# Loading the first pair's values during the gathering, in four pieces, into the second pair's space

**Profile.** One profiled execution on the slowest core, in us unless ns is written; L12 is line 12 of the kernel. 1 busy time (PEld: TensorE's weight loads), 2 busy tenths in 40 slices (PEclk: granted clock), 3 DMA queues, 4 the chain that ended last, 5 costly groups with the idle time before them and its releaser, 6 DMA issues.

```text
span 533.2 us, 18423 instructions; the slowest of 8 cores (527.6 to 533.2 us)
## 1 busy us (share of the span) xinstructions
PE 481.4 (90%) x7451; PEld 385.4 (72%) x7451; DVE 479.1 (90%) x607; ACT 417.2 (78%) x541; POOL 39.9 (7%) x46
## 2 busy tenths in 40 slices
PE   5799889999999998776979999999999999999991
PEld 5799889999999998766626666566666656556561
DVE  3765999999999996999689899998999989999996
ACT  4685879999999899998458788778887788756560
POOL 2000000000000000000010012020212103020200
PEclk9899999999999999797999999999999999999997
DMA  8978543010010240048404026140372206000002
GB/s 255 320 214 257 184 160 101 4 22 23 3 22 4 59 124 21 2 100 221 160 1 151 10 68 185 69 160 1 90 228 73 89 4 157 2 1 2 2 1 79
DMA packets 8802, 48.37 MB, mean 91 GB/s; under 512 B 1288, under 2 KB 1288, under 8 KB 5648
## 3 DMA queue, kind: packets, MB, share of 16 engines
q1 hardware_dynamic: 8720, 47.21, 29.3%
HBM read 37.75 MB, written 1.06 MB: 73 GB/s over the span
## 4 chain that ended last, share of the span: by engine, by line
PE 58%; DVE 20%; issue 10%; ACT 7%; DMA 2%; DVEq 1%; POOLq 0%; POOL 0%; SPq 0%; ACTq 0%
PE bank L602 13%; PE bank L628 9%; PE bank L717 8%; PE bank L742 7%; PE bank L635 6%; PE bank L721 6%; DVE mask_space L1313 5%; PE bank L702 5%; ACT mask_space L973 4%; PE bank L746 3%; ACT mask_space L895 2%; DVE mask_space L1306 2%; DVE x_hi_space L1248 2%; DVE mask_space L1129 1%; DVE mask_space L1136 1%
## 5 line engine op out<-in xcount | busy, mean ns | idle before, releaser
L973 ACT ACTIVATE mask_space<-bank,shift 128x1024 f32<-128x1024 f32 x128 | 135.8, 1111 | 58.6 <-PE bank L721 57.7
L1313 DVE TENSOR_TENSOR mask_space<-mask_space 128x1024 f16<-128x1024 f32 x128 | 157.5, 1271 | 11.7 <-ACT mask_space L973 6.0
L895 ACT ACTIVATE mask_space<-src_space,dst_up 128x512 fp8e4<-128x512 f32 x224 | 141.1, 714 | 0.0
L635 PE MATMUL bank<-mask_space 128*128 128x65 f16 x1408 | 121.9, 198 | 7.6 <-issue 3.7
L628 PE MATMUL bank<-mask_space 128*128 128x130 f16 x1344 | 110.4, 222 | 10.7 <-DVE mask_space L1136 6.0
L742 PE MATMUL bank<-x_hi_space,mask_space 128*128 128x129 f16 x1024 | 98.5, 220 | 3.6 <-DVE mask_space L1313 3.4
L742 PEld LDWEIGHTS bank<-x_hi_space,mask_space 128*128 128x128 bf16 x1024 | 90.5, 97 | 12.0 <-issue 4.7
L746 PE MATMUL bank<-x_hi_space,mask_space 128*128 128x65 f16 x1024 | 96.6, 192 | 0.0
L602 PE MATMUL bank<-w_space,x_hi_space 128*128 128x128 f16 (+1 forms) x1024 | 92.8, 223 | 3.7 <-issue 1.8
L635 PEld LDWEIGHTS bank<-mask_space 128*128 128x128 fp8e4 x1408 | 88.9, 100 | 8.6 <-issue 8.5
L746 PEld LDWEIGHTS bank<-x_hi_space,mask_space 128*128 128x128 f16 x1024 | 89.8, 98 | 7.3
(11 more groups left out here) (141 smaller groups left out, 544.7 us busy)
## 6 DMA issues: line engine op xcount, KB each, us to landing
mask_space<-in_xT SPq DMA_DIRECT2D x8, 1024.0 KB, 8.9
hp_space<-in_x2T SPq DMA_DIRECT2D x4, 2048.0 KB, 10.9
hp_space<-in_v SPq DMA_DIRECT2D x4, 2048.0 KB, 9.1
adj_space<-in_adjT SPq DMA_DIRECT2D x5, 1024.0 KB, 6.2
x_lo_space<-x_lo_space SPq DMA_DIRECT2D x16, 256.0 KB, 4.6
mask_space<-x_lo_space SPq DMA_DIRECT2D x16, 256.0 KB, 3.9
X<-in_adjT SPq DMA_DIRECT2D x3, 1024.0 KB, 7.3
src_space<-src_scratch SPq DMA_DIRECT2D x8, 256.0 KB, 5.1
```

What stands on the lines that cost most here:

```text
L635: last = nc.tensor.matmul(to[:, at : at + F1], rows, both[:, o, :], start=(first and o == 0), stop=(m == UNITS - 1), skip_group_check=True,)
L895: last = act.activation(steps[:, n % STEPS, t * IB : (t + 1) * IB], src_bc[:, h % 2, :], ACT.Relu, bias=dst_up[:, jt, h : h + 1], scale=ST ...
L973: act.activation(E[:, G % RING, :], psS[G % 2], ACT.Exp, bias=shift[:, h : h + 1], scale=SCALE).then_inc(e_ready, 1)
L1313: nc.vector.tensor_tensor(plo[:, G % RING, :], E[:, G % RING, :], Ehi[:, G % RING, :], ALU.subtract).then_inc(plo_done, 1)
```

**Starting point.**

| what | value |
| --- | --- |
| timed runs before | 533.41 and 551.13 us, median 542.27 |
| profiled execution | 534.79 us; span of its slowest core 533.2 us |
| cores of that execution | 527.6 to 533.2 us |
| TensorE matmul busy | 481.4 us (90%) |
| VectorE busy | 479.1 us (90%) |
| ScalarE busy | 417.2 us (78%) |
| chain that ended last | PE 58%, DVE 20%, issue 10%, ACT 7%, DMA 2% |
| VectorE's last negative mask of the gathering | from 251.96 us, 0.68 us long, the next instruction at 252.57 |
| first pair's values | issued at 236.75 us |
| second pair's keys, values | issued at 259.28 and at 285.85 us |
| a load of values, issue to landing | 8.6 to 13.3 us, median 9.1 |

**Computes.**

```python
# layer 0: graph attention, H = 8 heads, F = 64
hp = einsum('nd,hdf->hnf', x, W)
e = leaky_relu((hp @ a_src)[:, :, None] + (hp @ a_dst)[:, None, :], 0.2)
att = softmax(where(adj > 0, e, -9e15))
x = layernorm(x + elu(concat_heads(att @ hp)))
# layer 1: masked attention, 8 heads of 64
s = einsum('hnd,hmd->hnm', heads(x) * 64**-0.5, heads(x2))
x = layernorm(x + concat_heads(softmax(where(adj > 0, s, -9e15)) @ heads(v)))
```

**Modification.** The first pair's values get a space of their own, `v_first`, where the split values of the second pair will stand later. They are loaded in four pieces of 8 tiles, each after a unit of the gathering (45, 47, 49, 51), ahead of the stacking of the keys in the queue. `v_s` is then free for the second pair's values, whose load waits no longer for the first pair's split. The ones beside the second pair's values are written after the first pair's low parts. VectorE's row statistics over the first seven heads come ahead of its two no-edge tile operations, and the second of those goes behind the last statistics.

```diff
@@ -197,6 +197,7 @@
         k_s = view(hp_space, 0, F32, N)
         v_s = view(hp_space, N * 4, F32, NT, P)
         vs = view(x_hi_space, 0, F16, 2, 2, NT, VW)
+        v_first = view(x_hi_space, 2 * NT * VW * 2, F32, NT, P)
         ksq = view(w_space, 0, BF16, 2, PW)
         qT = view(w_space, 2 * PW * 2, F16, 2, 2 * IB).rearrange("p i (k n) -> p i k n", k=2)
         qq = view(src_space, 0, F16, SUB, 2, 3 * F).rearrange("p s h (k f) -> p s h k f", k=3)
@@ -336,6 +337,7 @@
         q_ps = sem("q_ps")
         qT_ready = sem("qT_ready")
         k_in = sem("k_in")
+        v_first_in = sem("v_first_in")
         v_in = sem("v_in")
         k_hi = sem("k_hi")
         k_lo = sem("k_lo")
@@ -406,6 +408,9 @@
 
             return adjT[:].rearrange("p (k g) n -> p k g n", k=2)[:, :, g, :]
 
+        def values(c):
+            return v_s if c else v_first
+
         def no_edges(g):
             return mT[:, :, g // 4, (0, 0, 1, 2)[g % 4], :]
 
@@ -414,6 +419,7 @@
 
 
         K_FIRST = {48 + 2 * i: i for i in range(PIECES)}
+        V_FIRST = [45 + 2 * i for i in range(PIECES)]
 
         KEY_LOW_AT, VALUE_LOW_AT = (16, 19, 20, 22), (26, 28, 31)
         LAST = H - 1
@@ -466,8 +472,15 @@
                         sp.wait_ge(gat_done, MU)
                     sp.dma_start(k_s, x2_v[c]).then_inc(k_in, 16)
 
+                def load_first_v(i):
+
+                    sp.wait_ge(hp_ps, QUARTERS * BLOCKS)
+                    sp.wait_ge(gat_done, V_FIRST[i])
+                    tiles = slice(i * PT, (i + 1) * PT)
+                    sp.dma_start(v_first[:, tiles], v[0][:, tiles]).then_inc(v_first_in, 16)
+
                 def load_v(c):
-                    if c == 0:
+                    if c == 1:
 
                         sp.wait_ge(tw_made, UCH)
                     else:
@@ -515,9 +528,10 @@
                 load_k(0)
                 load_src(6)
                 load_src(7)
-                stack_keys(0, 0)
-                load_v(0)
-                stack_keys(0, 1)
+                for i in range(PIECES):
+                    load_first_v(i)
+                for k in range(2):
+                    stack_keys(0, k)
                 for c in range(1, PAIRS):
                     load_k(c)
                     load_v(c)
@@ -561,8 +575,8 @@
                     rows = slice(e * F, (e + 1) * F)
                     nc.gpsimd.tensor_copy(a_steps[rows, :, e : e + H + 1 : H], a_sb[rows]).then_inc(a_laid, 1)
 
-                hold(tw_made, UCH)
-                nc.gpsimd.memset(vs[:, :, :, :, F:F1], 1.0).then_inc(v_ones, 1)
+                hold(hp_ps, QUARTERS * BLOCKS)
+                nc.gpsimd.memset(vs[:, 0, :, :, F:F1], 1.0).then_inc(v_ones, 1)
 
                 hold(norm_var, 1)
                 nc.gpsimd.tensor_tensor(rstd[:], rstd[:], mhalf[:], ALU.pow).then_inc(norm_root, 1)
@@ -572,6 +586,8 @@
                     nc.gpsimd.tensor_tensor(qk[:], qk[:], phalf[:], ALU.pow).then_inc(qk_root, 1)
 
                 bound_root(0)
+                hold(v_lo, PIECES)
+                nc.gpsimd.memset(vs[:, 1, :, :, F:F1], 1.0).then_inc(v_ones, 1)
                 for h in range(LAST):
                     if h % 2 == 1 and h // 2 + 1 < PAIRS:
                         bound_root(h // 2 + 1)
@@ -932,12 +948,15 @@
 
                 def value_part(c, i):
                     tiles = slice(i % 2 * NT // 2, (i % 2 + 1) * NT // 2)
-                    return vs[:, c % 2, i // 2, tiles, :], v_s[:, tiles, i // 2 * F : (i // 2 + 1) * F]
+                    return vs[:, c % 2, i // 2, tiles, :], values(c)[:, tiles, i // 2 * F : (i // 2 + 1) * F]
 
                 def value_high(c, i):
-                    act.wait_ge(v_in, c * 16 + 16)
                     if c == 0:
-                        act.wait_ge(v_ones, 1)
+                        act.wait_ge(v_first_in, PIECES * 16)
+                    else:
+                        act.wait_ge(v_in, c * 16)
+                    if c < 2:
+                        act.wait_ge(v_ones, c + 1)
                     need(act, pv_done, (c - 1) * 2 * GROUPS)
                     to, src = value_part(c, i)
                     act.activation(to[:, :, 0:F], src, ACT.Copy).then_inc(v_hi, 1)
@@ -1246,7 +1265,7 @@
                     tiles = slice(i % 2 * NT // 2, (i % 2 + 1) * NT // 2)
                     to = vs[:, c % 2, i // 2, tiles, :]
                     nc.vector.tensor_tensor(
-                        to[:, :, F1 : F1 + F], v_s[:, tiles, i // 2 * F : (i // 2 + 1) * F], to[:, :, 0:F], ALU.subtract
+                        to[:, :, F1 : F1 + F], values(c)[:, tiles, i // 2 * F : (i // 2 + 1) * F], to[:, :, 0:F], ALU.subtract
                     ).then_inc(v_lo, 1)
 
                 def query_low(c):
@@ -1435,10 +1454,9 @@
                     ).then_inc(mT_made, 1)
 
 
-                tiles_without(0, 0)
-                tiles_without(1, 2)
                 dve.wait_ge(x1_part, 2 * LAST)
                 most_stats()
+                tiles_without(0, 0)
                 dve.wait_ge(gat_done, MU)
                 scale_low(LAST)
                 add_high(LAST)
@@ -1448,6 +1466,7 @@
                 add_negative(LAST)
                 dve.wait_ge(x1_part, 2 * H)
                 norm_stats(0)
+                tiles_without(1, 2)
                 norm_lead(0)
                 for r in range(SUB):
                     norm_rows(r, slice(0, P), x1_first)
```

**Estimate beforehand.** VectorE (masks until 252.57) and TensorE (last gathering products near 259.0) were taken to alternate as the bound. 533.4 - 3.0 for the stalls + 1.5 taken back = 531.9, say 532 us, range 529 to 539.

**After the run.** The edit hardly moved the run time (-0.47%).

The kernel became a little faster. Over 17 runs of before and 18 of after, the medians are 536.87 and 533.56 us; the ratio is 0.9953 with a 95% interval of 0.9937 to 0.9969, about 2.5 us (0.0047 x 533.4). The ratio leaves out runs in which a die was disturbed; the medians do not. The profiled execution went from a span of 533.2 to one of 531.8 us. The forecast was 532 us from a base of 533.4, a gain of 1.4 us: the right side, about half the size. That base, 533.41 us, is the lowest of the 17 runs of before, so the gain of 2.5 us is taken from the ratio and not from the distance between 533.4 and a median.

The account below looks back on a forecast made before the run.

Parts of the forecast that it names:

- The main cause: End of gathering: 2 MB of first values, issued at 236.75, beside the stacked keys hold up TensorE, 2.35 and 0.67 us.
- instruction delivery: TensorE's last gathering units: the stalls of 2.35 and 0.67 us read as instructions held up behind the full DMA traffic.
- The 3.0 us that leave the chain: End of gathering: if both TensorE stalls go, up to 2.35 + 0.67 = 3.0 us leaves the chain.
- its idle time and the moved tile: VectorE ahead of the last head's numerators: 2.07 us idle plus 1.2 us of moved tile, 3.2 us, covers the 3.0.
- the no-edge tile behind the last statistics: VectorE's 1.38 us wait for GpSimd's root: one tile of about 1.2 us placed there is nearly free.
- The 1.5 us taken back for new stalls: About 1.5 us lost to second pair's values beside its keys in the serial stretch, and to stalls moving to the quarters.

**Why the prediction was right on the side and short on the size.**

- **The main cause, that the first values' load held up TensorE at the end of the gathering: right.** The change takes a 2 MB load away from about 237 us. Before, the slowest core's TensorE stood still for 2.35 and 0.67 us in the last units, with nothing shown that it waited for. The first of these stalls lay in a stretch in which the DMA engines were full (share 1.00 in 240 to 250). The second began at 253.13, when the share had fallen (0.27 in 251 to 252, 0.03 in 252 to 253); the next point shows that what it waited for came at 251.0, just as the traffic ended. After the change the share in 240 to 250 was 0.47 and no such stall was left. With the new loads alone, VectorE in its old order, the kernel took 532.75 us (0.995 of before). With everything changed but another 2 MB load put back at the old time, one that nobody waits for, it took 537.1 us (1.0033) and the stalls were back. In that kernel the first values still came early and into their own space, so neither their arrival nor their place gives the gain. The time from VectorE's seventh negative part to the last numerators was 6.87, 3.76, 4.72 and 8.10 us on the slowest cores of before, after and these two.

- **That the stall is instruction delivery: the traces bear it out.** The DMA queue named "instruction" (q8) brought 60 packets and 0.98 MB, so 16 KB each (a block, below); TensorE ran 7451 products and 7451 weight loads, 14,902 instructions, which is 248 for each packet. That queue in windows of 0.25 us, kernel before, slowest core, from 244.75 and from 251.00 us:

```profile
q8 instruction: 1, 0.02, 27.7%
...
q8 instruction: 1, 0.02, 32.1%
```

  Between those two no other such packet came; and TensorE's timeline of the same core is

```profile
247.67 5.46 PE L635 MATMUL bank<-mask_space 128*128 128x65 f16 x125 [2.35 <-issue]
253.80 5.39 PE L635 MATMUL bank<-mask_space 128*128 128x65 f16 x167 [0.67 <-issue]
```

  TensorE restarts 2.9 and 2.8 us after a block comes (247.67 - 244.75, 253.80 - 251.00). On two more cores, one of before and one with the load put back, five restarts came 2.5 to 3.0 us after a block. From one restart to the next lie 125 recorded products with as many weight loads, 250 instructions, on several cores of three kernels (with the old loads, with the old loads and the new VectorE order, and with the load put back): the stalls sit at fixed places of the program, not at fixed times. After the change the blocks came at 241.25, 246.0 and 251.0 us on the slowest core, 4.75 to 5.0 us apart in place of 6.25, and TensorE never ran dry. The distance alone does not make a stall: on another core after the change two blocks came at 238.0 and 244.5 us, while TensorE waited for masks between its products, and it did not run dry either. No run changed the delivery itself, so this part is read from the times in the traces. The Trainium skill, "Runtime: NRT & Kernel Launch", section "Instruction fetch mechanics", says that instructions are refilled in 16 KiB blocks of 256 over a DMA queue of their own, at a cost that is mostly hidden. The size agrees with the 60 packets of 0.98 MB; the hiding does not hold here, where TensorE stood still for up to 2.7 us in the kernel before, and the measurement decides.

- **The 3.0 us that leave the chain: right.** From VectorE's seventh negative part to the last numerators the slowest core went from 6.87 to 3.76 us, 3.1 us. The new limit is VectorE, as the forecast said, which set its idle time and the moved tile (2.07 + 1.2 us) against the 3.0. With the loads alone it was 4.72 us, 2.15 less than before, which is about that idle time.

- **That the no-edge tile behind the last statistics is nearly free: wrong.** This is the step that failed. The forecast put one of VectorE's two no-edge tiles into its wait of 1.38 us for GpSimd's root, at nearly no cost. From the last numerators to the norm's lead the time rose from 6.02 to 6.85 us. GpSimd's root took 1.78 us beside the tile and 1.04 us with VectorE idle, so 1.22 us of tile cost 0.83 us. The tile's leaving the place ahead of the numerators gave 0.96 us (4.72 to 3.76), a net of about 0.1 us. The new order with the old loads took 535.52 us, ratio 1.0014 (0.9994 to 1.0034): no gain.

- **The 1.5 us taken back for new stalls: mis-sized, it is nothing.** The forecast charged it for the second pair's values beside its keys and for stalls that move to the four pieces. The second pair's values now leave at 255.8 us behind the keys and filled the DMA share of 260 to 270 to 0.99. With that load put back to 283 us the share was 0.22, the kernel took 532.48 us (ratio 0.9953, the same as the change), and the time from the norm's lead to the first exponent was 7.63 to 7.79 us with and without it. Nor did the four pieces cost: VectorE began the seventh negative part between 248.9 and 252.9 us on all cores, against 248.7 to 252.6 before.

- **The sum.** On the slowest profiled cores: -3.1 + 0.8 = -2.3 us, of which 2.1 arrives at the first exponent (20.53 to 18.40 us). The forecast was -3.0 + 1.5. A cost was taken back, but the wrong one and nearly twice too large; that the sum still came out on the right side is in part luck. Luck too is that the time forecast, 532 us, came near the measured median of 533.56: it started from 533.4, the lowest of the runs of before, and the gain was forecast too small. The repeated runs give 2.5 us with an interval of 1.7 to 3.4 (0.0031 and 0.0063 of 533.4).

**What to carry to other kernels.**

An idle TensorE whose releaser is only "issue", while the DMA share is full, may be waiting for its own instructions; look at the instruction queue in small windows, and see whether the stalls sit the same number of instructions apart. The cure here was to move a bulk load that nobody wanted yet out of the stretch in which TensorE was on the path, into one where it waits for masks anyway. And filling another engine's wait with work is free only if the engine waited for is not slowed by that work.

**What the runs showed of the hardware that was not expected.**

- A full DMA share does not stall TensorE by itself. After the change the share was 1.00 too in 240 to 244 us, with the stacked keys alone, and no stall came; with the second pair's values it was 0.99 in 260 to 270, where TensorE issues few products (x39), and nothing was lost. At the end of the gathering the stalls came only where 2 MB of loads ran together with the stacked keys, in a stretch of many short products. Whether the mix of the two or the length of the full stretch (10 us against 4) decides was not tested.
- A third stall of 1.13 us came at 260.01 us with the load put back, after the loads had landed and before the next ones were issued (261.58). Its block came 5.5 us after the one before, with the engines nearly empty (share 0.01 in 254 to 260). Why is open; so is what exactly delays a block, since the records show only when its packet ran.
- The root on GpSimd, four numbers per partition, took 1.78 us beside VectorE's bitwise operation and 1.04 us alone. The timeline of GpSimd, first of the change, then of the kernel with the old order:

```profile
261.62 1.78 POOL L582 TENSOR_TENSOR rstd<-rstd,mhalf 128x4 f32<-128x4 f32 x1 [63.51 <-DVE rstd L1291]
```

```profile
262.25 1.04 POOL L582 TENSOR_TENSOR rstd<-rstd,mhalf 128x4 f32<-128x4 f32 x1 [64.76 <-DVE rstd L1291]
```

  The Trainium skill, "SBUF — State Buffer", section "SBUF: two separate sides", says that a VectorE operation with two SBUF inputs and a GpSimd operation that reads SBUF take turns on a shared port pair, held for a whole instruction. The trace agrees in the main: the tile ran from 261.29 to 262.51, so 0.89 us of it lay over the root, and the root was 0.74 us longer, 0.15 us less than if it had stood still for all of that.
- The granted clock of TensorE in 240 to 250 was 0.70 on the slowest core before and 1.00 after the change. It fell ahead of the long stall, which began at 245.32: it was 1.00 in 243 to 244, 0.55 in 244 to 245 and 0.50, the 1.2 GHz level, from 245 to 250; in 242 to 244 TensorE had worked 0.78 of 2 us. But it was 1.00 through 240 to 250 on another core of before, whose timeline is

```profile
245.52 4.08 PE L635 MATMUL bank<-mask_space 128*128 128x65 f16 x125 [1.73 <-issue]
252.29 5.59 PE L635 MATMUL bank<-mask_space 128*128 128x65 f16 x167 [2.69 <-issue]
```

  That core's time from the negative part to the numerators was 6.60 us, so the stalls cost time without the lower clock. The 125 products took 4.08 us there and 5.46 at the lower clock, but the stall behind them was 2.69 in place of 0.67 us: from one restart to the next it was 6.77 and 6.13 us. What the lower clock cost in these products was taken from the stall behind them.
